# Negated maxima split by ScalarE and GpSimd, mixture weights by DMA, state-space steps on ScalarE and TensorE

## What was changed

In head attention ACT writes the negated maxima and their high part from PSUM, and POOL computes the two lower parts; POOL's order is the parts of batch b-2, then the copies of values (Vh) for batch b. In the mixtures chunks 1 to 3 take the weights from SBUF, where SP loads them, broadcast over all partitions, from a copy in DRAM; the product with b2 is in bfloat16 parts, made by POOL during the preparation. In the state space ACT computes the step's absolute value and its positive part, and PE adds D*z and x to the sum in PSUM, which ACT copies out.

```diff
@@ -313,6 +321,16 @@
                 for r in (32, 64):
                     e.tensor_copy(raw.small[r:r + 1, 3, :].rearrange("o (h d) -> o h d", h=HEADS),
                                   along(raw.by_head[r:r + 1, :], HD)).then_inc(spread, 1)
+                e.wait_ge(spread, 2)
+                e.wait_ge(raw.rest_loaded, 16 * REST)
+                for group in range(3):
+                    rows = slice(group * W_STEP, (group + 1) * W_STEP)
+                    e.tensor_copy(b2_part[:, :], k.b2[:, :]).then_inc(b2_step, 1)
+                    e.wait_ge(b2_step, 3 * group + 1)
+                    e.tensor_copy(k.b2_parts[rows, :], b2_part[rows, :]).then_inc(b2_step, 1)
+                    e.wait_ge(b2_step, 3 * group + 2)
+                    e.tensor_tensor(k.b2[:, :], k.b2[:, :], b2_part[:, :], ALU.subtract).then_inc(b2_step, 1)
+                    e.wait_ge(b2_step, 3 * group + 3)
 
             @block.tensor
             def _(e):
@@ -545,9 +570,30 @@
                 for s in range(3):
                     e.wait_ge(zeroed, s + 2)
                     e.affine_select(out=pick[:, :, :], in_=pick[:, :, :], compare_op=ALU.not_equal, fill=1.0,
-                                    base=-W_STEP * s, pattern=[[-1, E], [0, 128]], channel_multiplier=1)\
+                                    base=-E * s, pattern=[[-1, E], [0, 128]], channel_multiplier=1)\
                         .then_inc(zeroed, 1)
                 e.wait_ge(zeroed, 5)
+
+            @block.sync
+            def _(e):
+
+                def keep(c):
+                    e.wait_ge(turned_dve, c)
+                    e.dma_start(kept[:, chunk(c)], whole[WHOLE, chunk(c)]).then_inc(weights_kept[c], 16)
+
+                def load(c, x):
+                    e.wait_ge(weights_kept[c], 16)
+                    wait(e, hw_ready, (c * E + x - SPREAD + 1) * HT if (c - 1) * E + x >= SPREAD else 0)
+                    e.dma_start(everywhere[:, x % SPREAD, :], kept[x:x + 1, chunk(c)].broadcast_to([128, CW])).then_inc(spread_loaded[x % SPREAD], 16)
+
+                keep(1)
+                for x in range(SPREAD):
+                    load(1, x)
+                for c in range(2, NC):
+                    keep(c)
+                for c in range(1, NC):
+                    for x in range(SPREAD if c == 1 else 0, E):
+                        load(c, x)
 
             @block.tensor
             def _(e):
@@ -573,22 +619,22 @@
                 def turn(c):
 
                     wait(e, turned_act, c)
-                    wait(e, turned_dve, c)
+                    wait(e, turned_dve, c - 1)
                     for q in range(4):
                         mm = e.transpose(k.bank[TURN][0:W_ROWS, q * 128:(q + 1) * 128], part[:, 4 * c + q, :], k.ident[:, :])
                     mm.then_inc(turned, 1)
 
                 def spread(c, x):
 
-                    wait(e, hw_ready, (c * E + x - 1) * HT)
-                    e.matmul(k.bank[W0 + x % 2][:, :], pick[:, x, :], partT16[:, bass.ds(c * CW, CW)],
+                    wait(e, hw_ready, (x - 1) * HT)
+                    e.matmul(k.bank[W0 + x % 2][:, :], pick[:, x, :], partT16[:, chunk(c)],
                              start=True, stop=True).then_inc(w_mm, 1)
 
                 def second(c, x):
 
                     if x == 0:
                         wait(e, x_done, c)
-                        e.matmul(k.bank[SUM][:, :], k.b2[:, :], partT[:, bass.ds(c * CW, CW)], start=True, stop=False)
+                        e.matmul(k.bank[SUM][:, :], k.b2_parts[:, :], partT16[:, bass.ds(c * CW, CW)], start=True, stop=False)
                     for s in range(HT):
                         wait(e, hh_ready, c * JT + x * HT + s + 1)
                         wait(e, hl_ready, c * JT + x * HT + s + 1)
@@ -740,11 +785,15 @@
 
                 def body(c):
                     for x in range(E):
-                        wait(e, w_mm, c * E + x + 1)
+                        if first_chunk(c):
+                            e.wait_ge(w_mm, x + 1)
+                            w = k.bank[W0 + x % 2][:, :]
+                        else:
+                            e.wait_ge(spread_loaded[x % SPREAD], c * (16 * E // SPREAD) + 16 * (x // SPREAD + 1 - E // SPREAD))
+                            w = everywhere[:, x % SPREAD, :]
                         for s in range(HT):
                             wait(e, h_ready, c * JT + x * HT + s + 1)
-                            e.tensor_tensor(h[:, x, s, :], k.bank[W0 + x % 2][:, :], h[:, x, s, :],
-                                            ALU.mult).then_inc(hw_ready, 1)
+                            e.tensor_tensor(h[:, x, s, :], w, h[:, x, s, :], ALU.mult).then_inc(hw_ready, 1)
                         for s in range(HT):
                             wait(e, hh_ready, c * JT + x * HT + s + 1)
                             wait(e, expert_done, c * E + (x - 3))
@@ -896,7 +946,25 @@
                             e.tensor_copy(Vh[:, u, j, :, :].rearrange("p (c s) x -> p s c x", s=2)[:, s, :, s * HC:(s + 1) * HC],
                                           V[:, bass.ds(2 * b + j, 1), :, :].rearrange("p a (c s) d -> p s (a c) d", s=2)[:, s, :, :])\
                                 .then_inc(vh_ready, 1)
-                per_batch(e, step)
+
+                def max_low_parts(b):
+                    e.wait_ge(negm_ready, b + 1)
+                    e.wait_ge(mhigh_ready, b + 1)
+                    e.tensor_tensor(nrest[:, :], negm[:, :], mparts[:, b % 2, 0, :], ALU.subtract).then_inc(nrest_ready, 1)
+                    e.wait_ge(nrest_ready, b + 1)
+                    e.tensor_copy(mparts[:, b % 2, 1, :], nrest[:, :]).then_inc(mmid_ready, 1)
+                    e.wait_ge(mmid_ready, b + 1)
+                    e.tensor_tensor(mparts[:, b % 2, 2, :], nrest[:, :], mparts[:, b % 2, 1, :], ALU.subtract).then_inc(mparts_ready, 1)
+                    e.wait_ge(mparts_ready, b + 1)
+
+                for b in range(B):
+                    if b < AHEAD:
+                        step(b, b % 2)
+                    else:
+                        max_low_parts(b - AHEAD)
+                        step(b, b % 2)
+                for b in range(B - AHEAD, B):
+                    max_low_parts(b)
 
             @block.scalar
             def _(e):
@@ -952,8 +1020,21 @@
                     e.activation(both[:, :, :], k.bank[6].rearrange("p (r t) -> p r t", r=2),
                                  ACT.Copy).then_inc(both_ready, 1)
 
+                def max_high_part(b):
+                    e.wait_ge(mt_ready, b + 1)
+                    wait(e, nrest_ready, b)
+                    e.activation(negm[:, :], k.bank[7][0:HEADS, 0:T], ACT.Copy, scale=-1.0).then_inc(negm_ready, 1)
+                    if b >= 2:
+                        e.wait_ge(max_loaded[(b - 2) % SLOTS], 16 * MAX_LOADS * ((b - 2) // SLOTS + 1))
+                    e.activation(mparts[:, b % 2, 0, :], k.bank[7][0:HEADS, 0:T], ACT.Copy, scale=-1.0).then_inc(mhigh_ready, 1)
+
+                for b in range(AHEAD):
+                    max_high_part(b)
+
                 def step(b, u):
                     for g in range(G2):
+                        if g == 2 and b and b + 1 < B:
+                            max_high_part(b + 1)
                         if g == 1 and not (isinstance(b, int) and b == 0):
                             both_out(b - 1)
                         wait(e, s2_ready, b * G2 + g + 1)
@@ -991,6 +1072,7 @@
 
                 def turn_max(b):
                     wait(e, max_ready, (b + 1) * G1)
+                    wait(e, mhigh_ready, b)
                     wait(e, x_done, b - AHEAD)
                     for s in range(2):
                         mm = e.transpose(k.bank[7][0:HEADS, s * 128:(s + 1) * 128], m[:, s, :], k.ident[:, :])
@@ -1027,7 +1109,7 @@
                 def turn_both(b):
 
                     wait(e, both_ready, b + 1)
-                    wait(e, mstep, min((b + AHEAD) * 5 + 1, B * 5))
+                    wait(e, mhigh_ready, min(b + AHEAD + 1, B))
                     wait(e, x_done, b)
                     for i in range(2):
                         for r in range(2):
@@ -1059,9 +1141,9 @@
                         if g:
                             values(b, u, g - 1)
                         if not (isinstance(b, int) and b == 0):
-                            if g == 2:
+                            if g == 3:
                                 turn_both(b - 1)
-                            if g == 4:
+                            if g == 5:
                                 turn_out(b - 1)
                     values(b, u, G2 - 1)
                     if ahead:
@@ -1112,21 +1194,6 @@
                                         k.bank[g % 2].rearrange("p (a t) -> p a t", a=2), AX.X, ALU.max)\
                             .then_inc(max_ready, 1)
                         between(g)
-                    e.wait_ge(mt_ready, b + 1)
-                    i = 5 * b
```

(133 more changed lines are left out.)

## The program it belongs to

```
def _L0_attn_b_ref(inputs, rotation_params, entangle_params):   # head attention, 16 heads of 8
    x = inputs.reshape(B, T, NUM_HEADS, HEAD_DIM).transpose(0, 2, 1, 3)
    q = x * rotation_params[None, :, None, :]
    k = x * entangle_params[None, :, None, :]
    attn_scores = jnp.einsum('bhid,bhjd->bhij', q, k) * scale
    attn_weights = jax.nn.softmax(attn_scores, axis=-1)
    out = jnp.einsum('bhij,bhjd->bhid', attn_weights, x)
...
def _L0_ffn_ref(x, gate_w, gate_b, w1, b1, w2, b2):             # mixture of 8 experts, top 2, run twice
    h = jax.nn.relu(jnp.einsum('nc,ech->neh', xf, w1) + b1)
    expert_out = jnp.einsum('neh,ehc->nec', h, w2) + b2
    out = jnp.einsum('ne,nec->nc', weights, expert_out)
...
def _L1_attn_b_ref(u, A_log, W_xdt, b_xdt, W_dt, b_dt, W_B, b_B, W_C, b_C, D):   # state space, 16 states
    dt = jax.nn.softplus(jnp.einsum('btr,dr->btd', x_dt, W_dt) + b_dt)
    def step(h, inputs):
        h = jnp.exp(dt_t[:, :, None] * A[None, :, :]) * h + dt_t[:, :, None] * B_t[:, None, :] * u_t[:, :, None]
        y_t = jnp.sum(h * C_t[:, None, :], axis=-1) + D * u_t
```

## Baseline

| | |
|---|---|
| time, median of 3 runs | 1216.71 us (1213.9 to 1222.95) |
| profiled execution: time, span | 1219.86 us, 1218.1 us |
| busy in the span | PE 955.2 us, DVE 955.8, ACT 736.9, POOL 324.7 |
| 250 to 400 us, most of head attention | of 150.00 us PE 129.90, DVE 83.06, ACT 78.59, POOL 10.44; granted clock 0.93 |
| first mixture, DVE's sum into x after chunks 0, 1, 2, 3 | starts at 114.70, 139.86, 164.94, 184.99 us |
| state space, one DVE operation: scan L1618, product L1623, v L1558, skip L1580, add L1586 | 1214, 691, 743, 739, 682 ns |

### One profiled run, no edit

How to read it: one execution, slowest core, us unless ns; L and a number is a source line. 1 busy time by engine, 2 the same in 40 slices (tenths; PEclk the granted TensorE clock), 3 DMA queues, 4 the chain that set the end, 5 groups by cost and what they waited for, 6 DMA issues and landing times. The chain is left out here.

```text
span 1218.1 us, 21966 instructions
## 1 busy us (share of the span) xinstructions
PE 955.2 (78%) x7017; PEld 585.7 (48%) x7017; DVE 955.8 (78%) x3504; ACT 736.9 (60%) x1185; POOL 324.7 (27%) x499
## 2 busy tenths in 40 slices
PE   6799984798898999855468888877777764988886
PEld 3357752133332677411247677742222233766665
DVE  4668895866743788686899999838999969999983
ACT  4487766044556777543668776646556566677672
POOL 2100004000001000024333444205565554343530
PEclk9999997588999999975879998998888986899999
DMA  8000003332300000000000000000000000000000
GB/s 218 2 1 1 1 0 69 114 54 40 43 3 1 1 2 0 1 0 0 2 2 1 2 2 2 2 1 1 1 1 1 1 1 1 6 6 7 10 6 10
DMA packets 29418, 18.72 MB, mean 15 GB/s; under 512 B 2923, under 2 KB 28284, under 8 KB 29308
## 3 DMA queue, kind: packets, MB, share of 16 engines
q1 hardware_dynamic: 26136, 14.74, 5.9%
q10 hardware_dynamic: 3172, 2.62, 0.7%
HBM read 12.96 MB, written 4.19 MB: 14 GB/s over the span
## 5 line engine op out<-in xcount | busy, mean ns | idle before, releaser
L1790 PEld LDWEIGHTS psum<-paired,onehot 128*64 128x64 f16 x2048 | 119.8, 208 | 33.1 <-DVE onehot L2214 20.6
L1790 PE MATMUL psum<-paired,onehot 128*64 128x64 f16 x2048 | 123.0, 288 | 15.4 <-ACT paired L1932 10.0
L961 ACT ACTIVATE P<-psum 128x1024 f32<-128x1024 f32 x64 | 65.5, 1024 | 97.7 <-PE psum L1008 97.7
L1111 DVE TENSOR_REDUCE m<-psum 128x2 f32<-128x512 f32 x128 | 81.7, 684 | 25.8 <-PE psum L987 22.6
L639 ACT ACTIVATE h<-psum,smallT 128x512 f32<-128x512 f32 x128 | 84.6, 687 | 26.9 <-PE psum L135 26.4
L751 DVE TENSOR_TENSOR hl<-h,hh 128x512 fp32r<-128x512 f32 x128 | 82.8, 688 | 22.0 <-ACT hh L647 19.0
L1404 POOL TENSOR_TENSOR Bu<-Bs,dtu 128x512 f32<-128x512 f32 x64 | 82.8, 1300 | 58.9 <-ACT Bs L1508 52.3
L647 ACT ACTIVATE hh<-h 128x512 fp32r<-128x512 f32 x128 | 75.8, 627 | 30.5 <-DVE h L746 30.3
L2076 POOL TENSOR_TENSOR WG<-WG,G 128x512 f32<-128x512 f32 x56 | 70.3, 1277 | 72.9 <-DVE expert L2198 71.3
L2136 DVE FIND_INDEX8 topi<-tops,sims 128x8 uint32<-128x32 f32 x512 | 83.1, 184 | 0.0
L1618 DVE TENSOR_TENSOR_SCAN h<-psum,Bu 128x512 f32<-128x512 f32 x64 | 77.7, 1215 | 6.2 <-ACT psum L1514 4.1
(11 more groups left out here) (311 smaller groups left out, 2311.9 us busy)
## 6 DMA issues: line engine op xcount, KB each, us to landing
slots<-attention_parts SPq DMA_DIRECT2D x32, 96.0 KB
attention_parts<-parts ACTq DMA_DIRECT2D x18, 128.0 KB, 4.1
slots<-attention_parts SPq DMA_DIRECT2D x32, 64.0 KB
xin<-in_L_attn_a_x_dram SPq DMA_DIRECT2D x4, 256.0 KB, 4.4
w<-in_L_ffn_w_dram SPq DMA_DIRECT2D x1, 1024.0 KB, 5.6
key_out<-in_L_ffn_key_out_dram SPq DMA_DIRECT2D x2, 512.0 KB
slots<-attention_parts SPq DMA_DIRECT2D x32, 32.0 KB
out_dram<-sorted_x SPq DMA_DIRECT2D x64, 16.0 KB
```

What stands on the lines that cost most here:

```text
L1111: e.tensor_reduce(m[:, g // 8, h:h + 2], k.bank[g % 2].rearrange("p (a t) -> p a t", a=2), AX.X, ALU.max)\
L1790: mm = e.matmul(k.psum[h * LOW:(h + 1) * LOW, O0 + 2 * q + i // 8, i % 8 * 4 * HI:(i % 8 + 1) * 4 * HI], onehot[:, a, :, n], paired[:, :, ...
```

## Expected

TensorE was taken to set the pace in head attention, VectorE in the state space. Head attention +77, mixtures -13, state space -10 and b2 +2 sum to +56 us: 1273 us predicted, range 1235 to 1308.

## Timing with the edit

Change in run time: +4.5%.

The changed kernel takes 1274.18 us (median of 4 runs, 1270.96 to 1274.86) beside 1218.22 us for the kernel before (4 runs, 1213.9 to 1222.95): a ratio of 1.0453, with a 95% interval of 1.0409 to 1.0498. The profiled execution has a span of 1269.0 us and a mean granted clock of 0.884, against 1218.1 us and 0.902 before.

The account below looks back on a forecast made before the run.

Parts of the forecast that it names:

- The main cause: Head attention, GpSimd: low parts queued behind copies of values begin only when the previous batch's values are done, losing a batch's slack.
- The chain behind it: Head attention, batch boundary: GpSimd's parts, maxima issues, query and key issues, then landing, in series; some 13 us instead of 3.
- landing: Head attention, end of the boundary's chain: queries and keys arrive about 2 us after their twelve issues.
- TensorE's slow matmuls after a wait: Head attention: after waiting, eight matmuls take 1.92 instead of 1.06 us; 3 to 5 us a batch, estimated +22 us.
- What the change saves in head attention: Five small operations leave VectorE: about 2.5 us at each of some seven boundaries, and 2.5 us in the prologue.
- The sum for the layer: Head attention: longer waits and slow matmuls, less the prologue's saving, make the stage lose about 77 us.
- The waits: Head attention, TensorE: some 13 us instead of 3 at five boundaries and 9 at a sixth, about +57 us.
- Mixtures and state space: Mixtures: middle chunks go from 25 us towards VectorE's 21.5, -13 us over both; state space: less VectorE work, -10 us.
- The splitting of b2: Mixtures, preparation: splitting b2 into parts adds a little, +2 us.

## Looking back

### Why the prediction was right

The forecast was 1273 us, slower, and 1274.18 us was measured. The mechanism was the one forecast; that the number agrees to about 1 us is in good part luck, since two of its terms were off by 15 to 17 us in opposite directions. The two profiled executions, from which the terms below are read, lie 50.9 us apart, the medians 56.0.

**The main cause, which the forecast named.** The parts of the negated maxima for batch b were put behind GpSimd's copies of the values for batch b+1, and these copies wait until TensorE has finished batch b-1. TensorE needs the parts to begin batch b. So a computation that used to be done a batch ahead started at the very moment it was needed, and TensorE stood still for 15.4 us at five boundaries and 7.7 at a sixth, 84.4 us in all. With only GpSimd's order changed, so that the parts come first, the kernel took 1196.0 us instead of 1274.2: that order is the cause. With head attention put back alone it took 1195.8 us, so nothing of the loss lies elsewhere.

**The chain behind it, which the forecast added up.** The forecast counted 13 us for a boundary: 3 for GpSimd, 3.8 for six issues of maxima, 4 for twelve issues of queries and keys, 2 for landing. From the end of the values to the next matmul the trace has 15.7. GpSimd (2.8 us) and the first issues (4.05) were about right, the second issues took 4.63, and from the last of them to TensorE's start it took 4.2 and not 2: that term, for which the forecast named no row, was half of what it is. SyncE's order amplifies the late parts: with it alone changed, loads ahead of the maxima, each boundary still waited about 7.4 us and the kernel took 1237.7 us. With GpSimd's order alone changed it still left 10.5 us of waits in four boundaries, and with both orders changed the kernel took 1176.4 us.
The Trainium skill's Trainium Architecture — The Big Picture, section Inside one NeuronCore, says that each engine has an instruction stream of its own and that the engines synchronise only through semaphores. The trace agrees: ScalarE had written the inputs of GpSimd's three small operations by 231.64 us, but they stood in GpSimd's stream behind a wait of 24.90 us and ran from 247.06 us.

**TensorE's slow matmuls after a wait: right in kind, too large in size.** The forecast added 22 us for them. The eight matmuls at 264.55 us, after the 15.4 us stop, took 1.92 us, and the next eight at 267.14 us 1.06; the granted clock was 0.50, its level of 1.2 GHz, from 261.86 to 266.50 us, and 1.00, its level of 2.4 GHz, from 268.20 to 278.20 us. A batch between its waits took 17.0 to 18.4 us at a mean granted clock of 0.85 to 0.78, and 15.4 us at 1.00 in the kernel with both orders changed. Beside that kernel TensorE was busy 14.4 us longer in the loop of batches (126.9 us, 112.5). But the kernel before, with its own stops of 2.4 us and a mean clock of 0.91, was already busy for 121.8 us, so the change added only 5.1 us of slow matmuls. The forecast took the whole price of a slow stretch as new, though the slow matmuls from which it read that price stood in the kernel before.
The Trainium skill's TensorE: Matmul & The Clock Gate, section Part 1: The HAM clock gate (the "warmup" mystery), gives the gate two states, 1.2 and 2.4 GHz. The trace agrees: 1.92 and 1.06 us for the same eight matmuls stand nearly two to one.

**What the change saves in head attention: about as much as forecast, in part by another way.** The forecast took some 17 us off the boundaries and 2.5 off the prologue, the two batches of maxima ahead of the loop. With both orders changed the layer takes 171.5 us, against 194.9 in the trace before and 190.5 in a second trace with the old function: 19 to 23 us less. Waits for VectorE give 11.1 us of it (13.9 to 2.8) and the prologue 1.5 to 3.3; the rest is faster matmuls, 112.5 us of busy time against 121.8 and 119.2. That kernel also has SyncE's new order, and how much of the gain belongs to the split alone is not shown.

**The sum for the layer.** Beside the kernel before, TensorE stood idle 71.8 us longer in the loop (forecast +57), its matmuls took 5.1 us longer (forecast +22), and the stretch ahead of the loop became 3.5 us shorter (forecast 2.5): +73.4 us, where the forecast had +77. The waits were forecast 15 us too small, above all because the chain of a boundary took 15.7 us and not 13; the slow matmuls 17 us too large. These errors offset each other.

**Mixtures and state space.** Forecast were -13 and -10 us; the traces have -10.1 and -12.2. A middle chunk of a mixture went from 25.1 us to 23.1 and not to the 21.5 that VectorE alone would need: VectorE still waits for TensorE or ScalarE by some 0.3 us in most steps. In the state space VectorE was the limit, and its busy time there fell by 13.3 us; ScalarE, with 5.7 us more, did not take the gain back. The splitting of b2, forecast at +2 us, cost nothing: in the trace of the change GpSimd ended it at 56.85 us, and ScalarE's last operation of the preparation at 57.09; in each of the four other traces with this preparation it also ended before ScalarE.

### What to carry to other kernels

Work moved to an idle engine gets that engine's program order: ask what the instruction in front of it waits for, and whether the moved work used to be done earlier than that. A result that is needed at the start of a batch must not stand behind a wait for the end of the batch before, however small it is. Then look at the in-order queue that passes it on: here one late semaphore held back twelve loads that did not depend on it, and doubled the wait.

### What the runs showed that was not expected

A stop of the same length did not always cost the same clock. In the kernel with the old head attention, batches with one stop of 2.39 us each took 17.3 us at a granted clock of 1.00, 18.9 at 0.91 and 20.2 at 0.83. With the same waits, two traces of that function differ by 4.4 us in the layer (190.5 and 194.9 us), 2.6 of it in TensorE's busy time in the loop; so a gain of a few microseconds in this layer can't be read from one trace.

TensorE went on 4.2 us after the last issue of a set of twelve loads (768 KB in all), while the six small rows of maxima at the sixth boundary were issued by 417.43 us and TensorE ran at 418.60, 1.2 us later.

The broadcast weights cost no wait: 48 loads of 256 KB took 3.2 us in the median and at most 7.7 to land, and with four buffers no engine of the mixture waited for them.
